# One-hot digits of an edge histogram laid out with the kept column outermost, each digit stored four times

## What was changed

The array was ordered digit, half, lane, column, so that a matmul took 128 values 28 apart (56 bytes). It is now ordered digit, column, lane, so that columns 2c and 2c+1 with their 64 lanes are 128 adjacent values. The lanes shrink from 64x28 to 64 values, written as 16 groups of 4, and each digit is stored four times, so that the comparison still has adjacent values in the last dimension of all its operands. It still has 3,584 values per instruction; the copy that makes the digits bf16 writes 448 instead of 112.

```diff
-        onehots = padded[:, 0:2 * LO * CAP // 2 * 2 // 2].bitcast(BF16).rearrange("p (h a j c) -> p h a j c", h=2, a=2, j=LO)
+        onehots = padded[:, 0:LO * CAP].bitcast(BF16).rearrange("p (h c j) -> p h c j", h=2, j=LO)
...
-        lanes = sb("lanes", [P, LO, CAP // 2], BF16)
+        lanes = sb("lanes", [P, LO // 4, 4], BF16)
...
-        kept_lohi = sb("kept_lohi", [P, 2, CAP], BF16)
+        kept_lohi = sb("kept_lohi", [P, 2, CAP, 4], BF16)
...
-            st.add(nc.gpsimd.iota(lanes[:, :, :], [[1, LO], [0, CAP // 2]], base=0, channel_multiplier=0,
+            st.add(nc.gpsimd.iota(lanes[:, :, :], [[4, LO // 4], [1, 4]], base=0, channel_multiplier=0,
...
-                    both = [onehots[:, h, :, :, c].rearrange("p a j -> p (a j)") for h in range(2)]
+                    both = [onehots[:, h, 2 * c:2 * c + 2, :].rearrange("p a j -> p (a j)") for h in range(2)]
                     mm = nc.tensor.matmul(hist, both[0], both[1], start=(c == 0), stop=(c == CAP // 2 - 1))
...
-                st.add(V.tensor_copy(kept_lohi[:, :, :], kept_i[:, 1:3, :]))
+                st.add(V.tensor_copy(kept_lohi[:, :, :, :], kept_i[:, 1:3, :].unsqueeze(3).to_broadcast([P, 2, CAP, 4])))
...
                 for h in range(2):
-                    digits = kept_lohi[:, h, :].rearrange("p (a c) -> p a c", a=2)
-                    ins = V.tensor_tensor(onehots[:, h, :, :, :],
-                                          lanes[:, :, :].unsqueeze(1).to_broadcast([P, 2, LO, CAP // 2]),
-                                          digits.unsqueeze(2).to_broadcast([P, 2, LO, CAP // 2]), ALU.is_equal)
+                    ins = V.tensor_tensor(onehots[:, h, :, :].rearrange("p c (j f) -> p c j f", f=4),
+                                          lanes[:, :, :].unsqueeze(1).to_broadcast([P, CAP, LO // 4, 4]),
+                                          kept_lohi[:, h, :, :].unsqueeze(2).to_broadcast([P, CAP, LO // 4, 4]), ALU.is_equal)
```

## The computation

```python
x = x + _L0_conv_ref(_ln_c(x), offset_w, offset_b, dcn_w)      # deformable convolution
t = _to_tokens(x)                                              # 4096 tokens of 128
...
e = leaky_relu(a_src[src] + a_dst[dst], negative_slope=0.2)    # 524288 edges + loops
...
denom = segment_sum(ee, dst, num_segments=M)
agg = segment_sum(msg, dst, num_segments=M).reshape(M, HEADS * NUM_EXPERTS) + b_gat
...
out = out + g[..., None] * (hh @ W2[ei] + b2[ei])              # 4 experts, top 2
```

## The kernel as it stood

| what | before |
|---|---|
| median of 3 runs | 786.85 us |
| profiled execution, its span | 785.26 us, 783.5 us |
| busy: TensorE, VectorE, ScalarE, GpSimd | 640.6, 537.5, 430.7, 415.2 us |
| share of the chain that ended last: TensorE, VectorE | 63%, 28% |
| of it L589 and L1184 | 13% and 6% |
| busy in the 50 us from 100 us on: TensorE, VectorE, ScalarE, GpSimd | 39.31, 33.53, 35.90, 39.03 us |
| the same from 300 us on | 43.55, 27.97, 38.19, 31.34 us |

### Its profile

How to read it: one execution, slowest core, us unless ns; L and a number is a source line. 1 busy time by engine, 2 the same in 40 slices (tenths; PEclk the granted TensorE clock), 3 DMA queues, 4 the chain that set the end, 5 groups by cost and what they waited for, 6 DMA issues and landing times.

```text
span 783.5 us, 11274 instructions
## 1 busy us (share of the span) xinstructions
PE 640.6 (82%) x3722; PEld 524.9 (67%) x3722; DVE 537.5 (69%) x1696; ACT 430.7 (55%) x1235; POOL 415.2 (53%) x401
## 2 busy tenths in 40 slices
PE   6764877977977979879798897989966999999806
PEld 4553766866766877768677686767845777777505
DVE  6768765487465375654746737465579988989897
ACT  5655968676957758666676775764432221000037
POOL 2073777777756556655665655620073566662023
PEclk9996989898989989999998998989888999999959
DMA  8564666666664544554445554420020111110002
GB/s 260 166 203 146 205 199 191 213 192 194 194 180 148 167 156 135 170 168 136 152 148 167 152 158 120 150 68 1 7 44 7 41 24 24 25 24 4 0 2 107
DMA packets 55339, 94.99 MB, mean 121 GB/s; under 512 B 19056, under 2 KB 34032, under 8 KB 55280
## 3 DMA queue, kind: packets, MB, share of 16 engines
q0 software_dynamic: 25600, 76.50, 32.5%
q1 hardware_dynamic: 29680, 17.75, 7.8%
HBM read 87.49 MB, written 6.71 MB: 120 GB/s over the span
## 4 chain that ended last, share of the span: by engine, by line
PE 63%; DVE 28%; ACT 4%; DMA 2%; issue 2%; SPq 0%; DVEq 0%; ACTq 0%
PE bank L560 14%; PE bank L589 13%; PE bank L708 11%; PE bank L625 7%; PE bank L571 6%; DVE padded L1184 6%; PE bank L614 4%; PE bank L699 3%; DVE kept L1146 2%; PE bank L539 2%; DVE x_tok L1496 2%; ACT arena L830 2%; DVE arena L1062 2%; DVE keys L1150 2%; DVE padded L1303 1%
## 5 line engine op out<-in xcount | busy, mean ns | idle before, releaser
L444 POOL DMA_INDIRECT arena<-cells,idx_i x288 | 309.3, 1074 | 198.7 <-PE bank L560 94.5
L830 ACT ACTIVATE arena<-arena,corner_w 128x128 f32<-128x128 f32 x896 | 272.5, 393 | 0.0
L560 PE MATMUL bank<-ident,arena 128*128 128x128 f32 x1152 | 163.6, 299 | 84.3 <-DVE arena L1062 79.6
L560 PEld LDWEIGHTS bank<-ident,arena 128*128 128x128 f32 x1152 | 147.1, 155 | 114.2 <-issue 100.2
L462 POOL DMA_INDIRECT padded<-src_rows,pk_src x80 | 89.0, 1112 | 55.9 <-DVE act_gate L1318 30.1
L838 ACT COPY scratch<-bank 128x384 f32<-128x384 f32 x96 | 45.7, 477 | 122.0 <-PE bank L560 121.9
L589 PE MATMUL bank<-padded 128*128 128x128 bf16 x448 | 108.0, 401 | 0.0
L708 PE MATMUL bank<-scratch,arena 128*128 128x320 f32 x320 | 91.4, 442 | 10.4 <-DVE scratch L1286 10.4
L571 PE MATMUL bank<-dcnw_sb,scratch 128*128 128x128 f32 x576 | 87.4, 292 | 0.0
L708 PEld LDWEIGHTS bank<-scratch,arena 128*128 128x128 f32 x320 | 60.5, 194 | 39.6 <-DVE scratch L1286 14.9
L589 PEld LDWEIGHTS bank<-padded 128*128 128x128 bf16 x448 | 63.2, 144 | 27.8
(11 more groups left out here) (240 smaller groups left out, 683.5 us busy)
## 6 DMA issues: line engine op xcount, KB each, us to landing
arena<-cells,idx_i POOLq DMA_INDIRECT x288, 3.5
scratch<-in_L_ffn_edge_index_dram SPq DMA_DIRECT2D x32, 128.0 KB, 2.4
padded<-lo_rows SPq DMA_DIRECT2D x8, 320.0 KB, 3.4
chan<-in_x_dram SPq DMA_DIRECT2D x4, 512.0 KB, 5.1
cells<-n_tok SPq DMA_DIRECT2D x4, 512.0 KB, 3.9
out_dram<-chan SPq DMA_DIRECT2D x8, 256.0 KB, 2.0
cells<-n_tok SPq DMA_DIRECT2D x4, 448.0 KB, 4.6
padded<-src_rows,pk_src POOLq DMA_INDIRECT x80, 2.6
```

Source lines behind the costliest of these rows:

```text
L444: nc.gpsimd.indirect_dma_start(cell[:, u, k, :, :].rearrange("p c f -> p (c f)"), None, squares[t // TB], bass.IndirectOffsetOnAxis(ap=idx ...
L560: mm = nc.tensor.matmul(banks[m % 2][:, j * P:(j + 1) * P], cell[:, t % 2, 3 * g + j, c, :], ident[:, :], is_transpose=True, start=(c == 0 ...
L830: ins = nc.scalar.activation(cell[:, u, k, c, :], cell[:, u, k, c, :], ACT.Copy, scale=corner_w[:, t, c, k:k + 1])
```

## Measured

The kernel now needs 7.5% less time.

The changed kernel takes 726.53 us (median of 8 runs, 726.09 to 730.84) where the kernel before, run beside it, takes 785.33 us: a ratio of 0.9254, 95% interval 0.9236 to 0.9271, or 58.8 us less.

The account below looks back on a forecast made before the run. The prediction took a chain alternating between TensorE and VectorE in each segment as the bound. Counting matmuls give back 52 to 77 us, less 5 to 10 us near ScalarE's and GpSimd's limit: likeliest gain 58 us, 728 us, within 710 to 752.

Parts of the forecast that it names:

- two terms of its sum: Gain of 52 to 77 us from 448 counting matmuls, and 5 to 10 us taken off for ScalarE and GpSimd.
- Two-byte values should not be slower than four-byte ones: Counting matmul, 226 ns of the chain against 109 ns for f32 turning: the difference was put down to 56-byte steps.
- A matmul falls from 226 ns of the chain to between 109 and 55 ns: Counting matmuls on TensorE: with adjacent operands 448 of them give back 52 to 77 us.
- The f32 turning matmul: TensorE's turning matmul of the same shape, adjacent operands, 109 ns of the chain: the most expected for a counting matmul.
- Nearly all of it comes from the chain: Cycle per segment, about 75 to 550 us: nearly all of the 52 to 77 us shortens the chain.
- VectorE's burst: VectorE's some 10 us per segment after the last count: adding, two one-hot instructions and the next keys.
- TensorE's next turning: TensorE's turning matmuls, which can go on only after VectorE's some 10 us of work in each segment.
- 5 to 10 us are lost: First stretch: ScalarE and GpSimd near their limit once a cycle of 27 us shrinks by 3 to 4 us.
- The comparison keeps its 2.02 us: VectorE's comparison should stay at 2.02 us, its last dimension still being adjacent.
- The slower case that the prediction named: Runs of four too short, comparisons about 4 us each, 64 us on the chain, about 795 us; slower: chance 0.05.
- grows from 237 to some 550 ns, mostly hidden: Digits' copy, writing four times as much: 5 us more over 16 segments, before VectorE's wait.
- its best case: Counting matmul at half of the f32 turning matmul's 109 ns, 55 ns, giving back 77 us over 448 matmuls.

## Looking back

### Why the prediction was right

The prediction was 728 us, and 726.53 us was measured, 58.8 us less than the kernel before. The main cause is the one that it named, more narrowly: the counting matmuls' moving operand no longer steps by 56 bytes from value to value. With only that operand put back to steps in the changed kernel, the time is 783.65 us; with only the stationary one put back, 726.63 us. The mechanism came out as forecast; that the figure lies so close is in part luck, as two terms of its sum were off and offset each other.

- **Two-byte values should not be slower than four-byte ones, so the 56-byte steps are the reason.** Right. With both operands in steps the changed kernel took 785.11 us and a matmul lasted 401 ns again. The prediction did not tell the two operands apart, and only the moving one matters much: a stepped weight load takes 150 ns instead of 98 and is mostly hidden beside the matmuls, and 9 matmuls take 0.57 us of the chain instead of 0.50. The Trainium skill ("SBUF — State Buffer", "Specifications (TRN2)") says that full bandwidth takes at least two hits in each 16-byte line, and that each crossing to a new line is penalised. The moving operand agrees with that, at 224 ns in steps against 56 ns adjacent; the stationary operand, at 63 against 56 ns, hardly shows it. No run varied the length of the step, so why a step costs the moving operand this much stays open.
- **A matmul falls from 226 ns of the chain to between 109 and 55 ns, 52 to 77 us in all.** Right, at its far end: 56 ns, about 75 us. The f32 turning matmul of the same shape, at 109 ns, was a safe bound and no estimate: the two-byte one takes half of it.
- **Nearly all of it comes from the chain, since VectorE idles while it waits for the counts.** Right for ten of the sixteen segments, those in which the experts' matmuls run; they gave back 4.5 of 4.7 us each (32.7 to 28.2 us per segment). There TensorE's work, the counting in it, releases VectorE's burst, which releases TensorE's next turning. The wait was named too narrowly: VectorE waited for the counts themselves five times (37.2 us), and otherwise for the experts' matmuls that come behind them on TensorE (117.2 us in 20 waits from 90 to 545 us).
- **ScalarE and GpSimd, busy for 72 to 78% of the first stretch, come near their limit; 5 to 10 us are lost.** Right in kind, too small in size: 75 us of TensorE's time became 59 us, so 16 were lost. Some 11 lie in the first four segments, most of which lie before the experts' matmuls set in; they shrank by 2.0 us each instead of 4.7; the rest is spread, less than 2 us in any other stretch. In the first four segments 18 gathers of 1.375 us, 24.8 us per segment, are the new limit. The busy share hid how near it was: it leaves out the 0.30 us between two gathers, and with them GpSimd needed 24.8 of the 26.8 us that a segment took before. With one gather in nine left out, these segments took 21.95 us, 4.8 less than before the change, and the changed kernel 716.58 us, while the kernel before did not gain (787.40 beside 786.64 us). So ScalarE, whose work was the same, took nothing measurable of the gain there. The two misjudged sizes, a gain that was larger and a loss that was larger, offset each other; that 728 came within 2 us of 726.53 is luck to that extent.
- **The comparison keeps its 2.02 us.** Right, and it is what the change stands on: 2,019 ns in both kernels. The slower case that the prediction named, each comparison doubling and about 795 us, is real for a neighbouring form. With each digit stored once and read with a step of 0 over the lanes, a comparison took 3,886 ns and the kernel 784.11 us, no gain to speak of. Runs of four adjacent values are thus enough to keep the rate, and a step of 0 in the last dimension of one operand loses it. The Trainium skill ("VectorE: DVE Perf Modes", "Mode 2×_1P — pack two bf16 into one 32-bit read") asks for 16-bit values with a step of 1 or -1; the pair of 2,019 and 3,886 ns agrees.
- **The copy that makes the digits bf16, and now stores each four times, grows from 237 to some 550 ns, mostly hidden.** Right: it grew to 413 ns, 2.8 us over 16 segments, and stands nowhere on the chain of the changed kernel from 85 to 510 us. With the same larger copy and both operands in steps the kernel took 785.11 us beside 785.55 us of the kernel before, so no cost of it shows.

### What to carry to other kernels

When a matmul of two-byte values lasts longer than one of four-byte values of the same shape, look at the step of its moving operand: here 56-byte steps made a matmul take four times as much of the chain (224 ns against 56), while the same steps in the stationary operand cost almost nothing (63 against 56). If an array's order has to serve both VectorE and TensorE, storing a small operand a few times over so that every operand has short adjacent runs can satisfy both: 176 ns more per copy saved 3.7 us per pair of comparisons. And size the gain of each stage apart, against the next engine's total per turn of the loop: the gathers of a segment, counted with the pauses between them, were 2 us below the cycle before, and became the cycle. A busy share of 78% did not show that.

### What the runs showed that was not expected

- The stationary operand may be read in 56-byte steps at 63 ns per matmul against 56 ns; its longer load, 150 against 98 ns, stays hidden.
- An adjacent bf16 matmul of 128x128 takes 56 ns of the chain, half of the f32 one's 109 ns: the prediction had this only as its best case.
- A gather that GpSimd starts while VectorE compares ends 0.81 to 0.83 us after the comparison, in all 28 cases of the changed kernel; it then lasts 2.1 us on average instead of about 0.95. With each digit stored once, the comparison of 3.9 us made such gathers last 3.9 us on average, and so it also lengthened the first four segments, in which the gathers are the limit.
- With one gather in nine taken away, GpSimd's waits for TensorE doubled (35.8 to 70.0 us) and the kernel still became 10 us faster: idle time of GpSimd as a whole did not show that it was the limit in one stretch.
